# First attention: the projection bias as a product, and the maximum subtracted head by head inside ScalarE's exponentials

## What was changed

The bias is no longer added to the tokens. Its row is loaded twice, split into a rounded high part and the rest (rows 0 and 32 of a tile `bp` of 96 rows, zero elsewhere), and a product of ones with that tile begins each output product. The scores are made negative, with a negative position bias and a minimum in place of the maximum. In units 0 and 1 VectorE subtracts as before; from unit 2 on ScalarE makes eight exponentials a unit, one per head, of minus the score plus the minimum as bias.

```diff
-                sp.dma_start(bp[:], io["bp"].to_broadcast([P, D])).then_inc(small, 16)
+                for r in (0, 32):
+                    sp.dma_start(bpr[r:r + 1], io["bp"]).then_inc(small, 16)
...
+                        nc.gpsimd.memset(f32(ones[:]), 1.0).then_inc(pones, 1)
+                        pool.wait_ge(pones, 1)
+                        nc.gpsimd.memset(f32(bp[:]), 0.0).then_inc(pones, 1)
+                        pool.wait_ge(pones, 2)
...
-                    product(bankY[t % 2][:], [x for k in range(KC - 1) for x in three(...)], stop=False)
+                    if t == 0:
+                        pe.wait_ge(pbias, 3)
+                    product(bankY[t % 2][:], [(ones[:], bp[:])], stop=False)
+                    product(bankY[t % 2][:], [x for k in range(KC - 1) for x in three(...)], start=False, stop=False)
...
                 def exp(n):
-                    act.wait_ge(st["sub"], n + 1)
-                    tile = sc[n % 3][:].rearrange("p j k -> p (j k)")
-                    nc.scalar.activation(tile, tile, ACT.Exp).then_inc(st["exp"], 1)
+                    if shifted(n):                     
+                        act.wait_ge(st["max"], n + 1)
+                        for j in range(HEADS):
+                            done = nc.scalar.activation(sc[n % 3][:, j, :], sc[n % 3][:, j, :], ACT.Exp, bias=mx[:, n % 2, j:j + 1], scale=-1.0)
+                        done.then_inc(st["exp"], 1)
+                    else:
+                        act.wait_ge(st["sub"], sum(not shifted(i) for i in range(n + 1)))
+                        tile = sc[n % 3][:].rearrange("p j k -> p (j k)")
+                        nc.scalar.activation(tile, tile, ACT.Exp, scale=-1.0).then_inc(st["exp"], 1)
...
+                act.wait_ge(pones, 2)
+                for r in (0, 32):
+                    nc.scalar.activation(bp[r:r + 1, :], bpr[r:r + 1, :], ACT.Copy).then_inc(pbias, 1)
                 exp(0)
...
-                    nc.vector.tensor_reduce(mx[:, n % 2, :], s3, AXX, ALU.max).then_inc(st["max"], 1)
-                    yield
-                    dve.wait_ge(st["max"], n + 1)
-                    nc.vector.tensor_tensor(s3, s3, mx[:, n % 2, :].unsqueeze(2).to_broadcast([P, HEADS, S]), ALU.subtract).then_inc(st["sub"], 1)
+                    nc.vector.tensor_reduce(mx[:, n % 2, :], s3, AXX, ALU.min).then_inc(st["max"], 1)
+                    if not shifted(n):
+                        yield
+                        dve.wait_ge(st["max"], n + 1)
+                        nc.vector.tensor_tensor(s3, s3, mx[:, n % 2, :].unsqueeze(2).to_broadcast([P, HEADS, S]), ALU.subtract).then_inc(st["sub"], 1)
...
                     dve.wait_ge(y_ready, t + 1)
-                    dve.wait_ge(pbias, t + 1)
                     nc.vector.tensor_tensor(xtok[:, t, :], xtok[:, t, :], bankY[t % 2][:], ALU.add).then_inc(y_done, 1)
...
                 in_turns(front(1), back(0))
+                dve.wait_ge(pbias, 2)
+                nc.vector.tensor_tensor(bp[32:33, :], bpr[32:33, :], f32(bp[32:33, :]), ALU.subtract).then_inc(pbias, 1)
                 dve.wait_ge(in_tok, 16)
-                for t in range(NT):
-                    nc.vector.tensor_tensor(xtok[:, t, :], xtok[:, t, :], bp[:], ALU.add).then_inc(pbias, 1)
```

More of the change, by code:

```diff
@@ L204, in build_program @@
     in_xT = [sem(f"A_inxT{k}") for k in range(KC)]; in_high = sem("A_inhigh"); in_low = sem("A_inlow"); in_tok = sem("A_intok")
-    clamped = sem("A_clamped"); gathered = sem("A_gathered"); small = sem("A_small"); pbias = sem("A_pbias")
+    clamped = sem("A_clamped"); gathered = sem("A_gathered"); small = sem("A_small"); pbias = sem("A_pbias"); pones = sem("A_pones")
     a_ready = sem("A_aready"); v_early = sem("A_vearly"); v_late = sem("A_vlate"); first = sem("A_first")
@@ L226, in build_program @@
         alibi = sb(mem, "Aalibi", [P, KC, D])
-        bqk = sb(mem, "Abqk", [P, 2, KC]); bv = sb(mem, "Abv", [P, KC]); bp = sb(mem, "Abp", [P, D])
+        bqk = sb(mem, "Abqk", [P, 2, KC]); bv = sb(mem, "Abv", [P, KC]); ones = sb(mem, "Aones", [96, P], F32R); bp = sb(mem, "Abp", [96, D], F32R); bpr = sb(mem, "Abpr", [33, D])
         pos = sb(mem, "Apos", [P, NT], I32); row = sb(mem, "Arow", [P, NT], U32)
@@ L254, in build_program @@
         v_blocks = lambda rows, j: V[rows].rearrange("p c b (m j d) -> p (c b m) j d", j=2, d=A_HD)[:, :, j, :]
+        shifted = lambda n: n >= 2
         def slot(n):
@@ L408, in output_early @@
                     pe.wait_ge(e_low, 2 * (t + 1))
-                    product(bankY[t % 2][:], [x for k in range(KC - 1) for x in three([w[:, k, :] for w in oS[t % 2]], [w[:, k, :] for w in wbig])], stop=False)
+                    if t == 0:
+                        pe.wait_ge(pbias, 3)
+                    product(bankY[t % 2][:], [(ones[:], bp[:])], stop=False)
+                    product(bankY[t % 2][:], [x for k in range(KC - 1) for x in three([w[:, k, :] for w in oS[t % 2]], [w[:, k, :] for w in wbig])], start=False, stop=False)
                 def output_last(t):
@@ L418, in _ @@
                         scores(t - 3)
-                pe.wait_ge(small, 80)
+                pe.wait_ge(small, 96)
                 for n in range(UNITS):
@@ L508, in _ @@
                     queries(0, h)
-                act.wait_ge(small, 80)
+                act.wait_ge(small, 96)
+                act.wait_ge(pones, 2)
+                for r in (0, 32):
+                    nc.scalar.activation(bp[r:r + 1, :], bpr[r:r + 1, :], ACT.Copy).then_inc(pbias, 1)
                 exp(0)
@@ L552, in front @@
                         dve.wait_ge(t_ready, n - 2)
-                    nc.vector.scalar_tensor_tensor(s3.rearrange("p j k -> p (j k)"), bankA[n % 2][:], 1.0 / A_HD, alibi[:, n // NT, :], ALU.mult, ALU.add).then_inc(st["masked"], 1)
+                    nc.vector.scalar_tensor_tensor(s3.rearrange("p j k -> p (j k)"), bankA[n % 2][:], -1.0 / A_HD, alibi[:, n // NT, :], ALU.mult, ALU.add).then_inc(st["masked"], 1)
                     yield
                     dve.wait_ge(st["masked"], n + 1)
-                    nc.vector.tensor_reduce(mx[:, n % 2, :], s3, AXX, ALU.max).then_inc(st["max"], 1)
-                    yield
-                    dve.wait_ge(st["max"], n + 1)
-                    nc.vector.tensor_tensor(s3, s3, mx[:, n % 2, :].unsqueeze(2).to_broadcast([P, HEADS, S]), ALU.subtract).then_inc(st["sub"], 1)
+                    nc.vector.tensor_reduce(mx[:, n % 2, :], s3, AXX, ALU.min).then_inc(st["max"], 1)
[3 more added lines that the diff above has]
+                        nc.vector.tensor_tensor(s3, s3, mx[:, n % 2, :].unsqueeze(2).to_broadcast([P, HEADS, S]), ALU.subtract).then_inc(st["sub"], 1)
                 def back(n):
@@ L590, in residual @@
                     ln_follow(dve, 0, t)
-                dve.wait_ge(small, 80)
+                dve.wait_ge(small, 96)
                 nc.vector.tensor_scalar(row[:], pos[:], 0, ROPE_ROWS - 1, ALU.max, ALU.min).then_inc(clamped, 1)
@@ L1623, in layouts @@
     heads = 8 * np.arange(KC)[None, :, None, None] + local[:, None]
-    a["alibi"] = bias[heads].transpose(0, 4, 1, 2, 3, 5).reshape(P, KC, D)
+    a["alibi"] = -bias[heads].transpose(0, 4, 1, 2, 3, 5).reshape(P, KC, D)
     a["own"] = np.tile(np.repeat(np.eye(4, dtype=np.float32), A_HD, 0), (2, 1))
```

## The program it belongs to

```python
qkv = hidden_states @ w_attn + b_attn
q, k, v = jnp.split(qkv, 3, axis=-1)
scores = jnp.einsum('bqhd,bkhd->bhqk', q, k) * SCALE          # SCALE = 1 / 16
bias = slopes[:, None, None] * rel[None, :, :]
scores = jnp.where(causal[None, None], scores + bias[None], -jnp.inf)
attn = jax.nn.softmax(scores, axis=-1)
out = jnp.einsum('bhqk,bkhd->bqhd', attn, v).reshape(B, S, HIDDEN)
return out @ w_proj + b_proj
...
x = _layernorm(x + _L0_attn_ref(x, ...), axis=-1)
```

## Baseline

| | before |
|---|---|
| time, median of 3 runs | 1686.52 us (1686.01 to 1686.56) |
| profiled execution, time / span | 1692.06 / 1690.1 us |
| busy over the span: TensorE, VectorE, ScalarE | 1588.4, 987.8, 660.3 us |
| mean granted clock of TensorE | 0.979 |
| line 482, exponential of 128x512, ScalarE | 32 times, mean 631 ns |
| line 559, subtraction of the maximum, VectorE | 31 times to 190 us, mean 785 ns |
| granted clock, 50 to 60 us and 60 to 70 us | 0.60 and 0.72 |
| TensorE busy, 120 to 130 us | 6.66 us of 10 |

### Its profile

How to read it: one execution, slowest core, us unless ns; L and a number is a source line. 1 busy time by engine, 2 the same in 40 slices (tenths; PEclk the granted TensorE clock), 3 DMA queues, 4 the chain that set the end, 5 groups by cost and what they waited for, 6 DMA issues and landing times. The chain is left out here.

```text
span 1690.1 us, 22766 instructions
## 1 busy us (share of the span) xinstructions
PE 1588.4 (94%) x8504; PEld 1276.1 (76%) x8504; DVE 987.8 (58%) x1948; ACT 660.3 (39%) x1193; POOL 202.4 (12%) x146
## 2 busy tenths in 40 slices
PE   8688699999999999999889999999999999989998
PEld 6565487787788778876777788788878877767876
DVE  5996777766765776677433442552553346246755
ACT  4475434433343443333333332332332323426541
POOL 8321040000000000000340000000000000703330
PEclk9899999999999999999999999999999999999999
DMA  6010011101110110100111110110110100202231
GB/s 231 29 45 30 5 59 51 61 15 39 38 50 1 63 50 13 38 13 26 45 52 38 38 51 1 61 50 12 50 54 21 38 13 25 77 10 73 77 92 50
DMA packets 26023, 75.44 MB, mean 45 GB/s; under 512 B 3888, under 2 KB 4624, under 8 KB 25680
## 3 DMA queue, kind: packets, MB, share of 16 engines
q1 hardware_dynamic: 25552, 73.16, 13.0%
q0 software_dynamic: 384, 1.05, 0.2%
HBM read 72.10 MB, written 2.10 MB: 44 GB/s over the span
## 5 line engine op out<-in xcount | busy, mean ns | idle before, releaser
L83 PE MATMUL bankY<-sb_Bwo,sb_BoT 128*128 128x512 f32 x768 | 194.4, 403 | 0.3 <-DVE sb_BoT L1077 0.3
L83 PE MATMUL bankY<-sb_Dwo,sb_DoT 128*128 128x512 f32 x768 | 192.3, 399 | 0.3 <-DVE sb_DoT L1077 0.3
L83 PE MATMUL bankA<-sb_xT,sb_Bwq 128*128 128x512 f32 x768 | 190.7, 397 | 1.1 <-issue 1.1
L83 PE MATMUL bankA<-sb_xT,sb_Dwq 128*128 128x512 f32 x768 | 189.9, 396 | 0.0
L83 PEld LDWEIGHTS bankY<-sb_Bwo,sb_BoT 128*128 128x128 f32 x768 | 141.6, 190 | 42.5 <-issue 13.2
L83 PEld LDWEIGHTS bankY<-sb_Dwo,sb_DoT 128*128 128x128 f32 x768 | 139.8, 188 | 41.7 <-issue 13.3
L83 PEld LDWEIGHTS bankA<-sb_xT,sb_Bwq 128*128 128x128 f32 x768 | 142.3, 188 | 35.7 <-issue 4.4
L83 PEld LDWEIGHTS bankA<-sb_xT,sb_Dwq 128*128 128x128 f32 x768 | 142.2, 188 | 33.9 <-issue 2.7
L1008 DVE TENSOR_TENSOR sb_BqT<-bankA,sb_Btable 128x512 f32<-128x512 f32 x64 | 44.2, 691 | 151.2 <-ACT sb_Bsw L905 151.2
L1044 DVE TENSOR_TENSOR sb_xtok<-sb_xtok,bankY 128x512 f32<-128x512 f32 x128 | 87.1, 681 | 53.7 <-PE bankY L83 53.6
L905 ACT ACTIVATE sb_Bsw<-bankA 64x512 f32<-64x512 f32 x160 | 94.7, 592 | 54.9 <-PE bankA L83 51.7
(11 more groups left out here) (273 smaller groups left out, 2985.8 us busy)
## 6 DMA issues: line engine op xcount, KB each, us to landing
sb_raw<-in_w_attn SPq DMA_DIRECT2D x80, 512.0 KB, 3.5
sb_raw<-in_q_gu SPq DMA_DIRECT2D x22, 256.0 KB, 2.7
sb_raw<-in_q_d SPq DMA_DIRECT2D x11, 256.0 KB, 2.6
sb_raw<-in_wqk SPq DMA_DIRECT2D x8, 256.0 KB, 2.6
sb_rawx<-in_xT SPq DMA_DIRECT2D x4, 512.0 KB, 5.9
sb_raw<-in_ctxT SPq DMA_DIRECT2D x4, 512.0 KB, 6.2
sb_xtok<-in_x_tok SPq DMA_DIRECT2D x1, 2048.0 KB, 12.9
sb_raw<-in_ctx_tok SPq DMA_DIRECT2D x4, 512.0 KB, 3.7
```

The source lines that it names most:

```text
L83: last = nc.tensor.matmul(out, lhs, rhs, start=start and i == 0, stop=stop and i == len(pairs) - 1)
```

## Expected

The slowest loop through TensorE, VectorE and ScalarE over the first attention's 32 units was taken to set the end. -11.4 - 2 + 8 + 4 = about -1.5 us gave 1685 us, range 1673 to 1697.

## Measured

Change in run time: +0.89%.

The change took 1700.1 us (median of 4 runs, 1697.34 to 1706.15) against 1686.26 us before in the same comparison: 13.8 us slower, ratio 1.0089 with a 95% interval of 1.0072 to 1.0106. The time lies 3.1 us above the predicted range.

What follows compares the result with a forecast made beforehand.

Steps and rivals of the forecast that it cites:

- VectorE's bias additions, -11.4 us: First attention, before the third unit's softmax: TensorE's 11.45 us idle behind eight bias additions on VectorE goes, 11.4 us off.
- The clock, -2 us: First attention, after TensorE's idle stretch: TensorE no longer goes on at half clock, 2 us off.
- The price of a head's exponential: ScalarE, first attention: eight overlapped exponentials with bias operand at an estimated 0.24 us each, 1.9 us a unit.
- The middle units, +8 us: First attention's middle: ScalarE needs 16.3 us for four units against 14.54; 10.5 us over six groups, counted as 8.
- A stall of the kernel before around 120 us: First attention, around 120 to 130 us: absorbs some of the middle units' 10.5 us, so 8 us is counted.
- The way to slower that the prediction named: VectorE's sum and maximum between two exponentials idle ScalarE 0.6 us every second unit: 1694 us; slower by over 0.2%: 0.32.
- The last eight units, +4 us: First attention's end: VectorE's split waits behind an exponential ending 0.6 us later after the maximum, adding about 4 us.
- The bias products, counted as nothing: First attention, TensorE: the eight bias products fall into stretches in which TensorE waits; nothing counted.

## Afterwards

### Why the prediction was wrong

The main cause of the loss: a unit's exponential, 0.63 us in one instruction of 128x512, became eight of 128x64 at 338 ns each, 2.01 us together. ScalarE's work in four middle units rose from 11.19 to 16.41 us, where four units had taken 14.54 us, and it also idles 1.48 us in them, so four units take 17.89 us. With the same order, but one exponential of 722 ns a unit, the kernel took 1667.56 us in place of 1700.1 us, 32.5 us less. With the eight exponentials put alone into the old kernel it took 1708.88 us, 21.5 us more than the 1687.42 us of that comparison; with the bias change alone it took 1681.08 us, 6.3 us less.

Point by point:

- **VectorE's bias additions, -11.4 us: right in kind, a little large.** The transposes of the second unit started at 50.07 us and not at 60.32 us, 10.3 us earlier. TensorE's idle time of 11.45 us is gone, but its work ahead of it came later: the first transposes stood at 46.92 us and not at 45.66 us.
- **The clock, -2 us: no gain is seen.** Before, TensorE ran on behind its idle stretch at a granted clock of 0.72 from 60 to 70 us, with the transposes of the second unit at the lower level of 1.2 GHz (1.11 us in place of 0.66 us). With the bias change alone the clock was 1.00 there and the second unit did get shorter, 4.60 us in place of 5.68 us. Yet the first three units together took 13.15 us (50.50 to 63.65 us) against 12.89 us (60.32 to 73.21 us). Started ten microseconds earlier, they run while GpSimd still splits weights, and there one of VectorE's multiplications took 2.38 us in place of 0.69 us. That this is what took the gain is read from the trace alone.
- **The price of a head's exponential: right.** The estimate of 0.24 us each, 1.9 us a unit, came out at 2.01 us. The Trainium skill, page "ScalarE: Activation LUTs", section "What ACT_TABLE_LOAD costs", gives about 280 ns and 0.833 ns a column for an activation with a bias operand, and an overlap of about 93 ns between neighbours. From that page eight of 64 columns are an estimated 8 x 333 - 7 x 93 = 2013 ns, and one of 512 columns 707 ns; the traces agree, with 2.01 us and 722 ns.
- **The middle units, +8 us: the step that failed.** It took ScalarE's busy time, 16.3 us, as the time of four units, and counted ScalarE's waits in the sum as nothing. The busy time was right (16.41 us); four units took 17.89 us. ScalarE idled 0.62 us for a minimum that VectorE takes behind the sum of the eight exponentials before, and 0.71 us for transposes of TensorE. Over the 23 units from the second to the twenty-fifth an idle 1.48 us in every four makes 8.5 us. With the minimum taken ahead of the sum four units fell to 17.27 us and the time to 1691.18 us.
- **A stall of the kernel before around 120 us, counted on to absorb 2.5 us: right in kind, too small.** Before, these 23 units took 89.84 us, 6.2 us more than 14.54 us for every four would make. Most of that lies at 117 to 128 us, where TensorE waited 3.34 us for a multiplication of 2.83 us on VectorE:

```profile
120.67 2.83 DVE L570 TENSOR_TENSOR sb_Asc<-sb_Asc,sb_Ari 128x512 f32<-128x512 f32 x1
...
123.55 0.99 PE L427 MATMUL bankT<-sb_ident,sb_Asc 128*128 128x128 f32 x4 [3.34 <-DVE sb_Asc L570]
```

  With the change the 23 units took 102.92 us, which is 17.89 us for every four with nothing on top. So the loss there is 13.1 us: 19.3 us from the longer units, less 6.2 us of old stalls that no longer show. That the miss is only 5 us is luck in part, as the idle time left out and the stall counted too small pull in opposite directions.
- **The way to slower that the prediction named was this one.** It let ScalarE idle another 0.6 us in every second unit, 9 us in all, and gave 1694 us. That is close to the 8.5 us in size, but half of the idle time is a wait for the transposes and not for the minimum. The time is 1700.1 us; why 1694 us is still too low lies in the other terms: it kept the clock's 2 us and had nothing for what came out behind the units.
- **The last eight units, +4 us: right.** The split stood behind the longer exponentials and was waited for 1.76 us instead of 0.60 us; the stretch took 46.98 us against 42.1 us, 4.9 us more. With VectorE subtracting in these units as before, it took 42.08 us and the kernel 1693.92 us.
- **The bias products, counted as nothing: some 4 us by the time, where is open.** Leaving them out of the kernel with the bias change alone took it from 1681.08 to 1677.03 us, in two comparisons whose ratio intervals overlap. The second attention starts only 0.7 us earlier without them. Behind that start, TensorE's waits for issue in the second attention were 3.5 us with the products and 1.5 us without. Why was not tried.

The measured terms are -10.3 + 13.1 + 4.9 us, 0.9 us more at the end of the first attention, and the 3.3 us behind it that go with the products, which were measured without the eight exponentials. They make 11.9 us of the 13.8 us; some 2 us are not assigned.

### What to carry to other kernels

Folding a subtraction into an activation's bias paid here when one instruction still covered the tile, 722 ns for 512 columns; in eight instructions, one a head, the same columns took 2.01 us, on an engine that had been idle 3.35 of 14.54 us and so turned into the limit. Before work is moved to an idle engine, write out the loop that it joins, producer and consumer in each engine's program order, and add the waits to the busy time: ScalarE's 16.41 us of work became 17.89 us. The softmax allows any shift that is common to a row's head, so a shared shift for all heads is worth a check of its range: the one-exponential kernel, with the first head's minimum for all eight, took 1667.56 us, 19.9 us less than the kernel before.

### What the runs showed of the hardware

TensorE's waits for issue in the second attention (215 to 800 us) were 0.4 to 1.5 us in total in the three kernels without the bias products, and 2.8 to 3.5 us, ahead of another instruction, in all five whose first attention had these eight more matmuls, earlier in the program. It goes with the program and not with the speed of the first attention, since the slowest and the fastest variant that have the products show 2.9 and 3.2 us.

VectorE's subtraction on a single row of 512 took 2.27 us in the change, and the additions of 128x512 that it replaced 2126 ns each, while other two-input instructions of 128x512 on VectorE took 681 ns. GpSimd was splitting weights at the same time in both cases. First the change, then the kernel with one exponential a unit, then the exponentials alone in the old kernel:

```profile
41.60 2.00 POOL L78 TENSOR_TENSOR sb_cT<-sb_raw,sb_zero 128x1024 fp32r<-128x1024 f32 x1 [0.91 <-DMA sb_raw<-in_ctxT]
41.88 2.27 DVE L618 TENSOR_TENSOR sb_Abp<-sb_Abpr,sb_Abp 1x512 fp32r<-1x512 f32 x1
...
41.99 0.68 DVE L618 TENSOR_TENSOR sb_Abp<-sb_Abpr,sb_Abp 1x512 fp32r<-1x512 f32 x1
42.33 2.10 POOL L78 TENSOR_TENSOR sb_cT<-sb_raw,sb_zero 128x1024 fp32r<-128x1024 f32 x1 [1.52 <-DMA sb_raw<-in_ctxT]
...
46.11 10.44 DVE L609 TENSOR_TENSOR sb_xtok<-sb_xtok,sb_Abp 128x512 f32<-128x512 f32 x8
48.91 2.03 POOL L78 TENSOR_TENSOR sb_Awbig<-sb_raw,sb_zero 128x1024 fp32r<-128x1024 f32 x1 [3.28 <-PE bankT L83]
```

In the change the row's subtraction starts while GpSimd's instruction runs and takes 2.27 us; in the kernel with one exponential it starts before GpSimd's and takes 0.68 us. The eight additions took 16.47 us in the kernel before, with GpSimd busy for 14.7 us of them, and 10.44 us where GpSimd had idled 3.28 us up to 48.91 us. So the length of these instructions went with GpSimd's work; no run was made to change that alone.
